# Bias sums of the second graph layer moved from GpSimd to VectorE

**Trace summary.** How to read it: one execution, slowest core, us unless ns; L and a number is a source line. 1 busy time by engine, 2 the same in 40 slices (tenths; PEclk the granted TensorE clock), 3 DMA queues, 4 the chain that set the end, 5 groups by cost and what they waited for, 6 DMA issues and landing times. The chain is left out here.

```text
span 1356.6 us, 19393 instructions
## 1 busy us (share of the span) xinstructions
PE 1259.3 (93%) x7776; PEld 724.0 (53%) x7776; DVE 838.6 (62%) x1374; ACT 626.6 (46%) x997; POOL 553.5 (41%) x246
## 2 busy tenths in 40 slices
PE   5999989999999699999957999969999999999998
PEld 3566763333333445555523444544556777777775
DVE  6897976899999691205002226363118888888885
ACT  5115878999998410010001111142016666666664
POOL 0000000588888788587881000003004444444443
PEclk9999999999999699999988999969999999999999
DMA  7579999411111411313110003071108777777750
GB/s 207 194 214 343 343 339 335 114 3 3 3 3 4 103 3 4 88 10 65 4 4 0 0 0 109 1 158 34 42 13 201 173 176 170 174 194 175 173 133 24
DMA packets 103928, 147.08 MB, mean 108 GB/s; under 512 B 72985, under 2 KB 73615, under 8 KB 101297
## 3 DMA queue, kind: packets, MB, share of 16 engines
q1 hardware_dynamic: 32911, 144.35, 37.8%
q0 software_dynamic: 70720, 1.06, 5.2%
q10 hardware_dynamic: 195, 0.27, 0.1%
HBM read 86.24 MB, written 59.05 MB: 107 GB/s over the span
## 5 line engine op out<-in xcount | busy, mean ns | idle before, releaser
L677 POOL DMA_INDIRECT edge_weights<-mem x170 | 375.8, 2210 | 325.7 <-issue 291.0
L415 PE MATMUL ps<-mem 128*128 128x417 f32 (+2 forms) x816 | 316.0, 543 | 4.5 <-DMA mem<-in_wk 3.4
L1632 POOL TENSOR_TENSOR mem<-mem 125x1250 f32<-125x1250 f32 x40 | 150.6, 3765 | 242.0 <-ACT mem L1724 242.0
L415 PEld LDWEIGHTS ps<-mem 128*128 128x128 f32 (+1 forms) x816 | 153.5, 191 | 143.2 <-issue 139.3
L492 PE MATMUL ps<-mem 125*128 125x417 bf16 (+1 forms) x1040 | 194.1, 348 | 4.0 <-DVE mem L1379 1.6
L1724 ACT ACTIVATE mem<-mem 125x1250 f32<-125x1250 f32 x80 | 108.3, 1353 | 113.2 <-DVE mem L1768 113.1
L492 PEld LDWEIGHTS ps<-mem 125*128 125x128 bf16 x1040 | 100.6, 97 | 97.7 <-issue 3.5
L1768 DVE CUSTOM_DVE_ANT_0 mem<-ps,mem 125x1251 f32<-125x1251 f32 x80 | 113.7, 1459 | 42.8 <-PE ps L1644 28.8
L1129 DVE SCALAR_TENSOR_TENSOR mem<-mem 125x834 f32<-125x834 f32 (+1 forms) x120 | 118.8, 1015 | 19.5 <-ACT mem L1040 18.7
L1048 ACT ACTIVATE mem<-ps,mem 125x834 f32<-125x834 f32 (+1 forms) x120 | 108.7, 964 | 9.9 <-PE ps L934 9.6
L1040 ACT ACTIVATE mem<-mem 125x834 f32<-125x834 f32 (+1 forms) x120 | 112.8, 1000 | 0.0
(11 more groups left out here) (165 smaller groups left out, 1414.0 us busy)
## 6 DMA issues: line engine op xcount, KB each, us to landing
edge_weights<-mem SPq DMA_DIRECT2D x12, 4072.0 KB, 42.8
mem<-edge_weights SPq DMA_DIRECT2D x10, 4375.0 KB
mem<-edge_keys_row SPq DMA_DIRECT2D x10, 1062.5 KB, 5.5
mem<-edge_weights SPq DMA_DIRECT2D x10, 507.8 KB
mem<-in_x SPq DMA_DIRECT2D x10, 448.0 KB
edge_masks<-mem SPq DMA_DIRECT2D x10, 305.2 KB
mem<-edge_masks SPq DMA_DIRECT2D x10, 273.4 KB
edge_weights<-mem POOLq DMA_INDIRECT x170
```

The source lines that it names most:

```text
L415: last = nc.tensor.matmul(bank(u)[:, 0:right.shape[-1]], left, right, start=(j == 0), stop=(j == len(pairs) - 1))
L677: pool.indirect_dma_start(table, bass.IndirectOffsetOnAxis(ap=widx[:, t:t + 1], axis=0), wsum[:, t, :], None, compute_op=ALU.add).then_inc ...
L1632: nc.gpsimd.tensor_tensor(p, p, weights[i % 2][:, :, 2 * pr + 1], ALU.mult).then_inc(s_wp, 1)
```

**Starting point.**

| What | Before |
|---|---|
| Median of three runs | 1361.08 us |
| Profiled execution: its time, its span | 1358.38 us, 1356.6 us |
| TensorE busy | 1259.3 us, 93% |
| VectorE busy | 838.6 us, 62% |
| GpSimd busy | 553.5 us, 41% |
| Ten bias sums on GpSimd (L1247) | start at 704.8 to 715.8 us, 1312 ns each |
| Granted TensorE clock, 690 to 697 us | 1.00 |
| Granted TensorE clock, 705 to 720 us | 0.50 |
| Granted TensorE clock, 720 to 725 us | 0.57 |
| Granted TensorE clock, 725 to 800 us | 1.00 |

**Computes.**

```python
def sage_conv(x, src, dst, Wl, Wr, b, num_nodes):
    summed = segment_sum(x[src], dst, num_segments=num_nodes)
    cnt = segment_sum(ones, dst, num_segments=num_nodes)
    mean = summed / maximum(cnt, 1.0)[:, None]
    return mean @ Wl.T + x @ Wr.T + b

h = maximum(layernorm(x), 0.0)
z = maximum(sage_conv(h, src, dst, Wl1, Wr1, b1, n), 0.0)
x = x + sage_conv(z, src, dst, Wl2, Wr2, b2, n)
```

**Patch.** The function of GpSimd that waits for the loaded bias and for the turned blocks, and then makes the ten sums, is removed with its call. VectorE makes the same ten sums, block by block, at the end of `z1_vector`, behind its ten masks. The same counter `s_b2add` is raised by each.

```diff
-        def sage1_gpsimd(pool):
-            pool.wait_ge(s_b2, 16)
-            pool.wait_ge(*h1_turned)
-            for i in range(NB):
-                nc.gpsimd.tensor_tensor(xn[:, i, :], xn[:, i, :], b2B, ALU.add).then_inc(s_b2add, 1)
-
         def sage1_tensor(pe):
...
                 nc.vector.tensor_scalar(made_masks[i % 2], counts[:, i, :], 0.0, EMPTY, ALU.is_le, ALU.mult).then_inc(s_mmade, 1)
-
+            dve.wait_ge(s_b2, 16)
+            for i in range(NB):
+                nc.vector.tensor_tensor(xn[:, i, :], xn[:, i, :], b2B, ALU.add).then_inc(s_b2add, 1)
...
                 count_gpsimd(pool)
-                sage1_gpsimd(pool)
                 qkv3_gpsimd(pool)
```

**After the run.** The kernel now needs 2.2% less time.

| What | Before | After |
|---|---|---|
| Median, same chip | 1360.21 us (4 runs, 1358.76 to 1361.65) | 1330.18 us (4 runs, 1329.98 to 1331.45) |
| Ratio | | 0.9781, 95% interval 0.9764 to 0.9798 |
| Profiled execution: its time, its span | 1358.38 us, 1356.6 us | 1330.31 us, 1328.5 us |
| TensorE busy | 1259.3 us, 93% | 1254.8 us, 94% |
| VectorE busy | 838.6 us | 845.5 us |

Most lines of the kernel after stand four to six lower than before: L1226 is the same, but L1372 is now L1368, L1401 is L1397 and L1315 is L1309.

What follows compares the result with a forecast made beforehand. TensorE (93% busy) was taken to bound the kernel, idling where the change acts because of the edge scatters. 22.37 us of idle time plus 1.96 us of clock, 24.3 us off 1361.08 us, gave 1336.8 us, between 1333 and 1341.5 us.

Steps and rivals of the forecast that it cites:

- The added work is free: VectorE behind its last mask: ten sums take 6.11 us, end near 580 us, 31 us before the copies need VectorE.
- The clock gives back 1.96 us: TensorE's sixteen products after the idle time: 8.99 us becomes 7.03 us, as the clock has no cause to fall.
- Nothing downstream takes the gain back: Behind the stretch TensorE is the limit again; scatters, over by 705 us, have some 177 us before the weight table is read.
- The strongest way to a slower kernel: VectorE's sums and GpSimd's scatters interfere: 2.2 us holds total 29 us and fit; over 6.2 us a sum passes 1361 us.
- the sum: Whole kernel: 22.37 us idle time and 1.96 us clock, together 24.3 us, taken off 1361.08 us, give 1336.8 us.
- The wait term: TensorE before its third block of the new x: the 22.37 us idle time, from GpSimd's late bias sums, goes.

**Why the prediction was right in kind and missed its range.**

**The main cause is the wait for GpSimd's scatters.** Before the change the ten sums stood behind 170 scatters in GpSimd's queue, and VectorE could not take blocks of the new x before they were done. TensorE therefore idled 22.37 us in one profiled execution and 30.92 us in another; after the change it does not idle there at all, and the stretch from its first product of the new x to the end of the third block fell from 45.17 to 20.67 us. With the sums on VectorE but VectorE made to wait for the scatters, the kernel took 1358.23 us beside 1368.03 us before; with the sums on VectorE and no such wait, 1332.47 us on the same chip. So the sums gave 9.8 us there (their 12.2 us on GpSimd, less 2.6 us that VectorE waited for the last scatter to land), and getting past the scatters 25.8 us. With the sums left on GpSimd and TensorE kept busy past the wait by 41.20 us of throwaway products, the kernel took 1374.37 us; without these products that would be 1333.2 us, an estimate within 1 us of the 1332.47 us.

**The added work is free: right.** The sums on VectorE were forecast at 6.11 us, in a free stretch of 38 us. They took 6.10 us, 572.87 to 579.0 us, 31 us ahead of the next copy. With the sums put directly ahead of the diagonal additions instead, the stretch was again 20.67 us, as TensorE has two banks to fill meanwhile.

**The clock gives back 1.96 us: right, and small.** The third block fell from 8.99 to 7.03 us. With TensorE kept busy through the idle time of the kernel before, the clock stayed at 1.00 and that block took 7.03 us too.

**Nothing downstream takes the gain back: right.** From the third block to layer four, the two profiles differ by 0.02 us. With GpSimd's scatters begun 11 us later in the changed kernel, the stretch was unchanged at 20.67 us.

**The strongest way to a slower kernel, VectorE's sums and GpSimd's scatters in each other's way: not seen on VectorE.** The sums kept their 0.61 us each. The scatters beside them took 2.5 us instead of 2.0 us, which cost nothing, as nothing waits for them. (Ten sums held for 2.2 us each would have taken 28 us and not 29 us; nothing hangs on it.)

**The failing step is the sum: one profile's wait of 22.37 us was subtracted as if it were a constant, and everything outside the stretch was put at nothing.** The forecast was 1336.8 us and the median 1330.18 us. Of the 6.6 us between them (terms rounded), 0.9 us are the median before, which became 1360.21 us with a fourth run instead of 1361.08 us, and 0.2 us the stretch, which lost 24.50 us in the two profiled executions, almost as forecast. 3.6 us lie in parts of the kernel that the change does not touch, for which the sum had no term. Without them the time would have been 1333.8 us, inside the range. The last 2.0 us are the median difference of 30.03 us less the 28.07 us between the two profiled executions.

The wait term missed in kind as well, though in the profiled pair it came out. It was read from one execution of 1358.38 us and subtracted from a median of 1361.08 us. The scatters can begin only when a fill of 48.9 MB in memory is through, and that moves: first scatter at 247.7 us and idle time of 22.37 us in one profile, 258.9 us and 30.92 us in another, on another chip, 1358.38 and 1367.18 us in all. With eight throwaway additions of GpSimd ahead of its first scatter, in the kernel before, the idle time was 33.67 us. The kernel before had medians of 1360.21, 1360.96 and 1368.03 us on three occasions, the last from 1362.45 to 1373.13 us over 16 runs; beside those 16, eleven runs of the kernel with the throwaway products, where TensorE does not stand for GpSimd, spread over 3.7 us, and four with the sums late on VectorE over 2.2 us. That points to the wait as the source of most of the spread. The changed kernel with its first scatter delayed, though, spread over 6.1 us in four runs, so it is not the source of all. The median before lay 2.7 us above the profiled execution, itself a sign that the median wait may have been longer than the profiled one; the idle time should have stood in the sum as about 22 to 25 us (22.37 us, and up to 2.7 us more), and the range had room only for 3.8 us of further gain. On the chip with the median of 1368.03 us the gain was 35.6 us.

**What stays open.** A longer wait would explain the last 2.0 us, but no trace of those runs shows it. Of the 3.6 us, 1.6 us cannot come from the moved sums: they are there at 205 us, where the same product starts at 205.20 us before and 203.61 us after, 370 us ahead of the first moved instruction. The other 2.0 us lie in the first 17 us of layer four, which took 16.80 us before and 14.80 us after, with a low stretch of the granted clock of 20.5 and 13.7 us. They do not go with the removed wait: this part took 14.79 us in the kernel whose VectorE waits for the scatters, in which TensorE idles 19.03 us, and 16.66 us in both other kernels without the wait (sums late on VectorE; scatters late). Of the four runs with the sums late, three took 1332.38 to 1332.61 us at a mean granted clock of 0.980 to 0.981 and one 1330.42 us at 0.985, so 2 us can come and go in one kernel. That makes it luck of the execution as far as the profiles tell; no experiment isolated it.

**What to carry to other kernels.**

An instruction that is last in a slow engine's queue waits for all that is ahead of it, however small it is: look in the waits for an engine that stands on a short group, then at what that group's own engine did before. When the removed wait ends on a long chain of DMAs, its length can vary as it did here and is not the number of one trace; compare the profiled time with the median, look at a second profile, and widen the range on the side of the longer wait.

**What the runs showed of the hardware.**

GpSimd additions and VectorE's two-input operations slow one another. With eight throwaway additions of GpSimd (125x512, f32) put ahead of its first scatter, VectorE's 125x832 operation beside them went from 1015 to 1853 ns, and the additions took 1.6 to 1.7 us each, where the ten bias sums of the same shape had taken 1.3 us beside an idle VectorE. The Trainium skill says in "SBUF — State Buffer", section "Who interferes with whom", that a VectorE instruction with two inputs in SBUF contends with a GpSimd instruction that reads SBUF; these rows agree.

The scatters felt VectorE too, less so. GpSimd's timeline after the change, beside the ten sums (572.87 to 579.0 us) and behind them:

```profile
575.32 2.49 POOL L677 DMA_INDIRECT edge_weights<-mem  x1 [0.52 <-DMA edge_weights<-mem]
578.32 2.52 POOL L677 DMA_INDIRECT edge_weights<-mem  x1 [0.50 <-DMA edge_weights<-mem]
581.13 1.98 POOL L677 DMA_INDIRECT edge_weights<-mem  x1 [0.30 <-issue]
```

Half a microsecond a scatter, while the sums kept their speed: the prediction had priced only the other direction. GpSimd's spans in a profile are rough, but the step from 2.5 to 2.0 us comes where the sums end, and with the sums moved to 683 us the scatters at 576 and 580 us took 1.99 and 1.98 us.
